# Split one-pass products in place of fp32 products in the second half of the first graph layer

## The edit

It acts where x1 is None, so in go1 alone. VectorE makes from aT a part a_up in the type ONE_PASS (float32r) by a copy, and the rest a_low by a subtraction; w1b is split likewise once at the start of the phase. Each fp32 product of 128 nodes by 256 outputs becomes three products, up*up, low*up and up*low. VectorE makes the parts of group g+1 ahead of the bias additions of group g. TensorE waits for s_low in place of s_aT, ScalarE overwrites aT after s_low in place of s_prod.

```diff
+        split = x1 is None
+        if split:
+            a_up, a_low = ([sp.sb(f"a_{n}{s}", [P, KC, ROWS], ONE_PASS) for s in range(2)] for n in ("up", "low"))
+            w_parts = [sp.sb(f"w_{n}", [P, KC, D], ONE_PASS) for n in ("up", "low")]
+            s_up, s_low, s_wup, s_wlow = (sp.sem(n) for n in ("up", "low", "wup", "wlow"))
...
                     if not at.below(2):
-                        act.wait_ge(s_prod, 2 * (g - 1))
+                        if split:
+                            act.wait_ge(s_low, g - 1)
+                        else:
+                            act.wait_ge(s_prod, 2 * (g - 1))
...
             def _(pe):
+                if split:
+                    pe.wait_ge(s_wlow, 1)
                 def step(at):
                     g, s = at.g, at.slot(2)
-                    pe.wait_ge(s_aT, KC * g + KC)
+                    if split:
+                        pe.wait_ge(s_low, g + 1)
+                    else:
+                        pe.wait_ge(s_aT, KC * g + KC)
...
                             for c in range(KC):
+                                if split:
+                                    node = slice((2 * j + k) * P, (2 * j + k + 1) * P)
+                                    ins = split_products(pe, prod[s][j][:, k, :], (a_up[s][:, c, node], a_low[s][:, c, node]),
+                                                         [p[:, c, :] for p in w_parts], c == 0, c == KC - 1)
+                                    continue
...
                 dve.wait_ge(s_w, 32)
+                if split:
+                    dve.tensor_copy(w_parts[0][:, :, :], w[:, :, :]).then_inc(s_wup, 1)
+                    dve.wait_ge(s_wup, 1)
+                    split_lower(dve, w_parts[1][:, :, :], w[:, :, :], w_parts[0][:, :, :]).then_inc(s_wlow, 1)
+
+                def parts(at):
+                    g, s = at.g, at.slot(2)
+                    dve.wait_ge(s_aT, KC * g + KC)
+                    if not at.below(2):
+                        dve.wait_ge(s_prod, 2 * (g - 1))
+                    dve.tensor_copy(a_up[s][:, :, :], aT[s][:, :, :]).then_inc(s_up, 1)
+                    dve.wait_ge(s_up, g + 1)
+                    split_lower(dve, a_low[s][:, :, :], aT[s][:, :, :], a_up[s][:, :, :]).then_inc(s_low, 1)
+
+                if split:
+                    parts(At(0, 0, 4))
                 def step(at):
                     g, s = at.g, at.slot(4)
+                    if split and not at.last(NG):
+                        parts(at.shift(1))
                     if not at.below(2):
                         dve.wait_ge(s_o, g - 1)
```

## The computation

```python
def _gin_conv(x, src, dst, n, W1, b1, gamma, beta, W2, b2):
    agg = jax.ops.segment_sum(x[src], dst, num_segments=n)
    h = x + agg
    h = jax.nn.relu(_batchnorm(h @ W1 + b1, gamma, beta))
    return jax.nn.relu(h @ W2 + b2)
...
h = _batchnorm(x, g0, b0)
h = _gin_conv(h, src, dst, n, W1a, b1a, g1, bt1, W1b, b1b)   # its  @ W1b  is what changes
h = jax.nn.relu(h)
h = _gin_conv(h, src, dst, n, W2a, b2a, g2, bt2, W2b, b2b)
return jax.nn.relu(h)
```

## Baseline

| | us |
|---|---|
| median of 3 runs | 6705.12 |
| lowest and highest | 6701.82, 6709.37 |
| the profiled execution, its time | 6705.05 |
| its span in the profile | 6702.8 |
| PE busy | 5350.0 |
| DVE busy | 4053.6 |
| ACT busy | 2698.9 |
| POOL busy | 2986.3 |

### Its profile

How to read it: one execution, slowest core, us unless ns; L and a number is a source line. 1 busy time by engine, 2 the same in 40 slices (tenths; PEclk the granted TensorE clock), 3 DMA queues, 4 the chain that set the end, 5 groups by cost and what they waited for, 6 DMA issues and landing times. The chain is left out here.

```text
span 6702.8 us, 93484 instructions
## 1 busy us (share of the span) xinstructions
PE 5350.0 (80%) x22486; PEld 3719.2 (55%) x22486; DVE 4053.6 (60%) x10854; ACT 2698.9 (40%) x4569; POOL 2986.3 (45%) x3142
## 2 busy tenths in 40 slices
PE   7966675555377799999999999658888987688799
PEld 3422222322255678888888888544445876344577
DVE  8867773333236967777777777317775332455566
ACT  1445511111133345555555555224445652344333
POOL 2643317777472133333333332667772027677300
PEclk9989986666688999999999999779999998899999
DMA  0059910000275544444444443558887976677799
GB/s 2 1 176 340 342 65 1 1 1 1 79 210 169 184 142 138 140 141 140 139 141 141 140 137 118 169 173 258 264 256 229 294 238 210 197 230 223 249 392 378
DMA packets 925707, 1147.33 MB, mean 171 GB/s; under 512 B 98496, under 2 KB 715502, under 8 KB 925622
## 3 DMA queue, kind: packets, MB, share of 16 engines
q1 hardware_dynamic: 493862, 595.42, 28.4%
q10 hardware_dynamic: 311232, 358.44, 15.2%
q0 software_dynamic: 120528, 192.58, 10.2%
HBM read 698.55 MB, written 514.30 MB: 181 GB/s over the span
## 5 line engine op out<-in xcount | busy, mean ns | idle before, releaser
L1742 POOL DMA_INDIRECT gi_a<-raw,all_dst_last x784 | 838.2, 1069 | 240.1 <-issue 234.4
L544 PE MATMUL srt_look<-srt_run,srt_ohlT 128*128 128x392 f32 x784 | 418.1, 622 | 285.0 <-DVE srt_waste L466 285.0
L1344 POOL TENSOR_TENSOR gru_rstd<-gru_rstd,all_minus_half 128x4 f32<-128x4 f32 x98 | 102.7, 1048 | 1156.2 <-DVE gru_shift L1565 1156.2
L1054 PE MATMUL sg_total<-sg_msg,sg_same 128*128 128x256 f32 (+1 forms) x1176 | 374.7, 474 | 219.8 <-DMA sg_msg<-h,all_src_otherT 73.5
L1335 POOL DMA_INDIRECT gru_c<-context,all_src_last x392 | 473.3, 1207 | 110.9 <-issue 105.2
L1956 DVE TENSOR_TENSOR go_lin<-go_prod,go_wide 128x512 f32<-128x512 f32 x392 | 271.2, 692 | 379.1 <-PE go_prod L1941 376.0
L1845 DVE SCALAR_TENSOR_TENSOR gi_sum<-gi_a,gi_has,gi_r 128x256 f32<-128x256 f32 x784 | 328.3, 480 | 277.3 <-DMA gi_a<-raw,all_dst_last 268.7
L1459 ACT ACTIVATE gru_new<-gru_pre,gru_bias 128x512 f32<-128x512 f32 x196 | 142.0, 725 | 749.8 <-DVE gru_pre L1529 749.8
L1103 ACT COPY sg_out<-sg_total 128x256 f32<-128x256 f32 (+1 forms) x588 | 219.0, 372 | 555.9 <-PE sg_total L1054 539.9
L585 POOL DMA_INDIRECT srt_got<-terms,all_ends_at x392 | 373.9, 954 | 119.5 <-issue 119.5
L1054 PEld LDWEIGHTS sg_total<-sg_msg,sg_same 128*128 128x128 f32 x1176 | 258.6, 230 | 287.0 <-issue 212.8
(11 more groups left out here) (327 smaller groups left out, 14047.5 us busy)
## 6 DMA issues: line engine op xcount, KB each, us to landing
yT<-gi_y ACTq DMA_DIRECT2D x194, 512.0 KB
go_yt<-yT SPq DMA_DIRECT2D x194, 512.0 KB, 11.9
raw<-sg_out SPq DMA_DIRECT2D x98, 512.0 KB
nrm_x<-in_x SPq DMA_DIRECT2D x97, 512.0 KB, 59.5
h<-nrm_h ACTq DMA_DIRECT2D x97, 512.0 KB
hT<-nrm_hT SPq DMA_DIRECT2D x97, 512.0 KB
gru_hT<-hT SPq DMA_DIRECT2D x97, 512.0 KB, 229.5
gru_x<-in_x SPq DMA_DIRECT2D x97, 512.0 KB
```

The lines of the kernel that those rows point to most:

```text
L544: pe.matmul(look[k][:, 0:AC], ohlT[s][:, k, :], run[k % 2][:, :], start=True, stop=True).then_inc(s_look, 1)
L1054: pe.matmul(total[k][:, 0:W], same[s][:, k, :], msg[s][:, k, :], start=True, stop=True).then_inc(s_tot, 1)
L1742: pool.indirect_dma_start(a4[at.slot(4)][:, k, :], None, raw, bass.IndirectOffsetOnAxis(ap=edges.last[:, n:n + 1], axis=0), bounds_check=d ...
```

## Forecast, written ahead of the run

The prediction took a serial ScalarE-VectorE chain as the bound: 5.87 us plus about 0.1 us of handovers, 5.97 us a group; 98 groups make 585 us, plus 2 us, replacing 352 us: 235 us more, 6,940 us, range 6,895 to 7,000.

## On the chip

Run time went up by 3.2%.

The kernel became slower: 6921.58 us, median of 4 runs (6917.59 to 6924.24), against 6703.6 us before (4 runs, 6701.82 to 6709.37). The ratio is 1.0323, 95% interval 1.0305 to 1.0341. The profiled execution took 6923.42 us with a span of 6921.8 us.

A forecast was written before the change was run, and what follows sets the result against it.

The forecast's parts named there:

- The chain and its direction: First gin_out phase: additions 1.38, relu 1.06, aT 1.51, copy 0.69, subtraction 1.23 us run serially; slower by over 0.2%: 93%.
- the handovers: Passing work between the serial steps of a group in the first gin_out phase: about 0.1 us on top of 5.87 us.
- The 2 us for the weights' parts: Splitting the weights for the first gin_out phase adds 2 us to its 585 us.
- The passes' own durations: VectorE's two added passes of 1,024 elements a group: subtraction 1.225 us, as in the GRU phase, copy about 0.69 us.
- TensorE hidden: First gin_out phase: TensorE's 24 products, 2.6 to 3.6 us a group, fit under the 5.97 us of ScalarE and VectorE.
- a TensorE at half clock: Alternative in the first gin_out phase: TensorE at half its clock gives a period a little over 6 us a group.
- The other side: VectorE and ScalarE overlap, VectorE's 3.3 us sets the group: phase 323 us, kernel 6,677 us; faster by over 0.2%: 5%.

## Afterwards

### Why the prediction was right

**The main cause.** The two new VectorE passes of group g+1 stand ahead of the bias additions of group g. ScalarE's relu waits for those additions and stands ahead of the next aT, and the passes wait for that aT. Relu, aT, copy, subtraction and additions so run one after the other, 5.78 us a group in place of 3.57 us, and the phase grew by 216 of the 218 us. With the relu put one group later and the same work on every engine, a group took 3.07 us and the kernel 6661.6 us; with the passes alone added and the fp32 products kept, the kernel took 6920.2 us, as slow as with the whole change (6921.6 us).

**The chain and its direction.** The prediction read this chain from the waits in the code and summed it from durations of the kernel before to 5.97 us a group and 6,940 us in all. Measured were 5.78 us and 6,921.6 us. The term that was mis-sized is the handovers: 0.1 us was added to the busy times (5.87 us), but instructions that are ready on the same engine start before the one ahead ends. The two additions took 1.28 us as a pair and not 1.38; aT started 0.97 us after a relu of 1.06 us, the additions 1.14 us after a subtraction of 1.23 us. Only where an engine waits on another or on its own result is something added (0.04 us from copy to subtraction, 0.03 us from aT to copy, 0.04 us from the additions to the relu). So the quickest turns take 5.69 us, 0.18 us less than the busy times; longer turns, which the prediction didn't have, bring the mean to 5.78 us. Net that is -0.1 us and not +0.1: 0.19 us by 98 is 19 us, about the size of the miss (18 us). The 2 us for the weights' parts weren't there either: they were made from 5105.4 to 5106.5 us, while ScalarE still waited for its first yt.

**The longer turns.** In the program's loop, whose body holds four groups, the relus start 5.69, 5.69, 5.98 and 5.86 us apart, over and over; of the turns written out around the loop, the first six and the last two full ones took 5.68 to 5.78 us. With 8 of the 24 products left the same four distances came back, so it isn't TensorE. That points at the turning of the loop on ScalarE and VectorE, some 0.1 us a group; no run took the loop away, so it isn't shown.

**The passes' own durations.** The subtraction was put at 1.225 us (measured 1.226), the copy at 0.69 us (measured 0.694). The copy had been inferred from two operations on 196 elements, 262 ns with one input and 365 ns with two, whose difference is half the elements' time. The Trainium skill, page "VectorE: DVE Perf Modes", section "The perf-mode tier table (the rule you actually need)", states that an fp32 copy between SBUF tiles runs at twice the rate of a two-input operation; the trace agrees also where the output is fp32r (694 against 1,226 ns on 1,024 elements).

**TensorE hidden.** The prediction allowed 2.6 to 3.6 us for a group's 24 products. They started 0.12 us apart at 2.4 GHz, which makes 2.9 us a group, and 0.21 us apart at 1.2 GHz, 5.1 us a group and outside that range; both are shorter than 5.78 us. With only 8 of the 24 products left, at 1.2 GHz throughout, the kernel took 6918.8 us. The Trainium skill, page "TensorE: Matmul & The Clock Gate", section "Back-to-back issue gap", gives the gap of an isolated product of N columns as N/2.4 + 2.5 ns warm and N/1.2 ns cold; for 256 columns that is, by estimate, 109 and 213 ns. These products came in a stream; the trace agrees at the lower level (0.21 us) and is a tenth above it at the higher one (0.12 us). The prediction also said that a TensorE at half clock would make the period a little over 6 us. Half clock throughout didn't occur (mean 0.85), but single groups ran all their 24 products at it, and those didn't stretch the turn: from 5265.2 us on they started 0.21 us apart, the last at 5270.3 us, and the additions that need them began at 5270.9 us, 5.90 us after the additions before, as in the same turn of the other rounds. In the whole phase the additions waited for products for 5.2 us, all of it in the first group and the last.

**The other side.** The strongest way to a faster kernel was that the two engines' work overlaps, at VectorE's 3.3 us a group and 6,677 us. The changed kernel didn't do that, but with the relu one group later it did: 3.07 us a group, 6661.6 us, 0.6% faster than the kernel before. The saving on TensorE (3.58 to 2.9 us a group at full clock) was real, and in the changed kernel it only became a longer wait.

**What stays open.** The 218 us are 216 us in the changed phase, 2 us less ahead of it and about 5 us more behind it, all in phases that the change doesn't touch: from the start of this phase's last product to the first product of the last phase it was 845.1 us before and 849.6 us after. Variants that differ from the changed kernel in this phase alone took 846.2 to 851.3 us there. So this looks like scatter of that stretch, which was not settled. Putting the two passes behind the bias additions was not tried. Moving the relu in the kernel before was not tried; there TensorE was busy for 350.9 of 355 us, so little could come from it, but that is an argument and no measurement.

### What to carry to other kernels

When work moves from a saturated engine to idle ones, add up not only each engine's busy time but the loop that the order of its instructions closes: each engine here took its instructions in program order, so a pass put ahead of an older result joins the loop. A pair of engines that each wait for the other, both half idle, shows such a loop in the last column of the instruction groups. It is cut by letting one engine take the older result a group later, here a few lines for 260 us (6921.6 to 6661.6 us). And a chain is best summed from start-to-start distances, as neighbours on one engine overlap by about 0.1 us.

### What the runs showed of the hardware

With no wait between them, VectorE's instructions started 0.08 to 0.09 us before the one ahead had ended (additions 1.14 us after the start of a subtraction of 1.23 us), ScalarE's likewise (0.97 us after a relu of 1.06 us). The weight loads of the one-pass products are shown with 192 ns each (at the clock of 1.00) although product and load pairs follow each other every 0.12 us: the duration of a load in the trace is not what it costs when loads follow each other. In bursts of one-pass products of 256 columns the starts are 0.12 us apart at the clock of 2.4 GHz and 0.21 us at 1.2 GHz. With the relu put one group later, DMA moved 339 GB/s in the middle of this phase, against 293 GB/s in the kernel before, and its share of 1.02 of the engines' time did not hold the phase back, since VectorE never waited.
